# Two of the three copies of image 0's k in layer 1 are issued from GpSimd, and the output bias products stand ahead of layer 1's first tokens

**Trace summary.** One profiled execution on the slowest core, in us unless ns is written; L12 is line 12 of the kernel. 1 busy time (PEld: TensorE's weight loads), 2 busy tenths in 40 slices (PEclk: granted clock), 3 DMA queues, 4 the chain that ended last, 5 costly groups with the idle time before them and its releaser, 6 DMA issues.

```text
span 109.5 us, 2416 instructions; the slowest of 8 cores (107.8 to 109.5 us)
## 1 busy us (share of the span) xinstructions
PE 100.8 (92%) x936; PEld 85.3 (78%) x938; DVE 71.5 (65%) x193; ACT 55.9 (51%) x100; POOL 23.5 (21%) x34
## 2 busy tenths in 40 slices
PE   5998999969999999997999999999979979999980
PEld 2574499959898888776989997998969868888760
DVE  5878924678878998275250569088909685998480
ACT  7238485752675656223323066879634764657400
POOL 8990090000010222220000000305080720222200
PEclk9999999999999999999999999999999999999999
DMA  2797025658628988000000000053586510000003
GB/s 45 189 219 214 7 78 147 180 176 233 168 72 242 239 270 259 29 3 0 0 0 6 0 0 0 13 155 99 164 238 181 153 54 0 3 6 0 0 0 110
DMA packets 6950, 10.82 MB, mean 99 GB/s; under 512 B 843, under 2 KB 6109, under 8 KB 6940
## 3 DMA queue, kind: packets, MB, share of 16 engines
q1 hardware_dynamic: 6940, 10.68, 35.0%
HBM read 4.66 MB, written 0.30 MB: 45 GB/s over the span
## 4 chain that ended last, share of the span: by engine, by line
PE 61%; DVE 11%; ACT 7%; SPq 7%; issue 6%; DMA 4%; POOL 1%; DVEq 0%
PE bank_b L548 7%; SPq L398 7%; PE bank_c L569 7%; PE bank_b L537 6%; PE bank_b L512 5%; PE bank_b L475 4%; PE bank_a L526 4%; DMA q_aug<-rel 4%; PE bank_b L704 3%; PE bank_a L590 3%; PE bank_a L704 3%; PE bank_b L725 3%; ACT ln_sq L1154 2%; PE bank_c L526 2%; PE bank_a L580 2%
## 5 line engine op out<-in xcount | busy, mean ns | idle before, releaser
L1090 ACT ACTIVATE probs<-bank_b 98x784 f32<-98x784 f32 x24 | 19.8, 825 | 10.6 <-PE bank_b L548 10.6
L892 DVE TENSOR_REDUCE neg_max<-bank_a 98x2 fp32r<-98x392 f32 x32 | 16.9, 550 | 3.7 <-PE bank_a L526 3.6
L548 PE MATMUL bank_b<-ident_r,neg_max 98*98 98x196 f32 x96 | 17.5, 267 | 0.0
L1257 POOL TENSOR_TENSOR attn<-attn,sums 128x196 f32<-128x196 f32 x11 | 6.7, 606 | 41.2 <-DVE sums L910 41.2
L548 PEld LDWEIGHTS bank_b<-ident_r,neg_max 98*98 98x98 f32 x96 | 12.0, 164 | 3.5 <-issue 2.8
L537 PE MATMUL bank_b<-q_aug,k_aug 128*98 128x196 f32 x96 | 12.7, 255 | 0.0
L526 PE MATMUL bank_a<-k_aug,q_aug 128*98 128x196 f32 x64 | 11.0, 256 | 0.6 <-issue 0.6
L892 DVE TENSOR_REDUCE neg_max<-bank_c 98x2 fp32r<-98x392 f32 x16 | 8.8, 552 | 4.2 <-PE bank_c L526 4.1
L569 PE MATMUL bank_c<-probs,v_aug 128*32 128x196 f32 x192 | 10.5, 335 | 0.0
L537 PEld LDWEIGHTS bank_b<-q_aug,k_aug 128*98 128x98 f32 x96 | 10.5, 163 | 0.0
L512 PE MATMUL bank_b<-full,rel_w 128*84 128x56 f32 x112 | 10.0, 257 | 0.0
(11 more groups left out here) (130 smaller groups left out, 181.0 us busy)
## 6 DMA issues: line engine op xcount, KB each, us to landing
conv_w<-in_conv_w SPq DMA_DIRECT2D x3, 771.8 KB
q_aug<-rel SPq DMA_DIRECT2D x16, 128.6 KB
q_aug<-high SPq DMA_DIRECT2D x8, 147.0 KB
k_aug<-high SPq DMA_DIRECT2D x8, 147.0 KB
q_aug<-low SPq DMA_DIRECT2D x4, 147.0 KB
k_aug<-low SPq DMA_DIRECT2D x4, 147.0 KB
w_qkv<-in_w_qkv SPq DMA_DIRECT2D x1, 432.0 KB
w_o_all<-in_w_o SPq DMA_DIRECT2D x1, 384.0 KB
```

Source lines behind the costliest of these rows:

```text
L548: ins = mm(dst[:, :, z * HALF:(z + 1) * HALF], neg_max[:, i, n, z:z + 1].to_broadcast([HALF, HALF]), ident_r[:].unsqueeze(1).to_broadcast( ...
L892: v.tensor_reduce(neg_max[:, i, 2 * p + m], tile_a(use)[0:HALF, 0:2 * T].rearrange("p (z t) -> p z t", z=2), AX_X, ALU.max, negate=True).t ...
L1090: s.activation(probs[0:HALF, pair % PROBS].rearrange("p m z t -> p m (z t)"), tile_b(use)[0:HALF, :, 0:2 * T], ACT.Exp).then_inc(b_done_of ...
L1257: v.tensor_tensor(attn[:, i, q, 0:T], attn[:, i, q, 0:T], sums[:, q, 0:T], ALU.mult).then_inc(attn_ready, 1)
```

**Timings so far.**

| what | value |
|---|---|
| time, median of 3 | 111.47 us |
| profiled execution: its own time | 111.66 us |
| its span, slowest core (core 4) | 109.5 us |
| spans of the eight cores | 107.8, 108.4, 108.3, 108.8, 109.5, 108.5, 108.6, 108.3 us |
| busy PE / DVE / ACT / POOL | 100.8 / 71.5 / 55.9 / 23.5 us |
| copies and loads | q1 hardware_dynamic, 10.68 MB, 35.0% of 16 engines |
| granted TensorE clock | 0.996 to 1.000 of full speed |

**Computes.**

```python
x = x + L0(_gn(x), ...)
x = x + L1(_gn(x), ...)
# L1, per image, 12 heads of 16:
qkv = x @ w_qkv.T + b_qkv
q, k, v = (layer_norm(dwconv3x3(t, w_pool), g, b) for t in (q, k, v))
attn = einsum('bqc,bkc->bqk', q * scale, k) + rel_h[..., :, None] + rel_w[..., None, :]
o = softmax(attn) @ v + q
return o @ w_proj.T + b_proj
```

**Change tried.** The two copies of image 0's k in layer 1 to the places `SPREAD_Q[0]` (high) and `SPREAD_Q[1]` (low) are issued from the GpSimd queue, each with a semaphore of its own; TensorE waits for these beside the others. SyncE goes on with one copy of k and then with image 1. `output_bias` moves from behind the last "early" tokens to ahead of the first. The order of the group norm products of image 1 among the early tokens is changed by one place each.

```diff
         steps += [("project", 0, 1), ("project", 0, 2), ("project", 1, 0), ("mean", 0, 0), ("project", 1, 1), ("var", 0, 0),
-                  ("project", 1, 2), ("early", 0, 0), ("early", 1, 0), ("mean", 1, 0), ("early", 0, 1), ("var", 1, 0),
-                  ("early", 1, 1), ("biases", 0, 0)]
+                  ("project", 1, 2), ("biases", 0, 0), ("early", 0, 0), ("mean", 1, 0), ("early", 1, 0), ("var", 1, 0),
+                  ("early", 0, 1), ("early", 1, 1)]
...
+        pool_moved = [sem(f"pool_moved{n}") for n in range(2)]
...
+        def move(eng, tile, first, rows, src, i, landed=None):
+
+            end = first + STRIDE * (rows - 1) + 1
+            eng.dma_start(tile[first:end:STRIDE, :, i].bitcast(F32).rearrange("r l c t -> r l (c t)"),
+                         src[:, i].rearrange("p c t -> p (c t)")).then_inc(landed or aug_loaded[i], 16)
...
-            load_k_high(1, 0)
-            load_k_low(1, 0)
+            sp.wait_ge(k_high_ready, G + 1)
+            move(sp, k_aug, SPREAD_Q[2], HD, high[:, 1], 0)
             load_q_high(1, 1)
...
-                pe.wait_ge(aug_loaded[0], 16 * MOVES * (layer + 1))
+                pe.wait_ge(aug_loaded[0], 16 * (MOVES * (layer + 1) - 2 * layer))
+                if layer:
+                    pe.wait_ge(pool_moved[0], 16)
+                    pe.wait_ge(pool_moved[1], 16)
...
+            pool.wait_ge(k_high_ready, G + 1)
+            move(pool, k_aug, SPREAD_Q[0], HD, high[:, 1], 0, pool_moved[0])
+            pool.wait_ge(k_low_ready, G + 1)
+            move(pool, k_aug, SPREAD_Q[1], HD, low[:, 1], 0, pool_moved[1])
             pool.wait_ge(sq_ready, 6)
```

More of the change, by code:

```diff
@@ L393, in take_wait @@
                 sp.sem_inc(passed, 1)
[L395 to L399, removed]
             def load_q_high(layer, i):
@@ L403, in load_q_high @@
                 for n in range(2):
-                    move(q_aug, SPREAD_Q[n], HD, high[:, 0], i)
+                    move(sp, q_aug, SPREAD_Q[n], HD, high[:, 0], i)
             def load_q_low(layer, i):
                 sp.wait_ge(q_low_ready, 2 + layer * (i + 1))
-                move(q_aug, SPREAD_Q[2], HD, low[:, 0], i)
+                move(sp, q_aug, SPREAD_Q[2], HD, low[:, 0], i)
             def load_k_high(layer, i):
@@ L412, in load_k_high @@
                 for n in (0, 2):
-                    move(k_aug, SPREAD_Q[n], HD, high[:, 1], i)
+                    move(sp, k_aug, SPREAD_Q[n], HD, high[:, 1], i)
             def load_k_low(layer, i):
                 sp.wait_ge(k_low_ready, G * layer + i + 1)
-                move(k_aug, SPREAD_Q[1], HD, low[:, 1], i)
+                move(sp, k_aug, SPREAD_Q[1], HD, low[:, 1], i)
             def load_rel(layer, axis, i):
@@ L424, in load_rel @@
                         sp.wait_ge(rel_low_ready, 2 * layer + axis + 1)
-                    move(q_aug, STRIDE * REL_FIRST + SPREAD_REL[2 * axis + part], H, rel[:, 2 * axis + part], i)
+                    move(sp, q_aug, STRIDE * REL_FIRST + SPREAD_REL[2 * axis + part], H, rel[:, 2 * axis + part], i)
             sp.wait_ge(q_rows_cleared, 1)
```

**Estimate beforehand.** TensorE, busy 92% of the span, was taken to set the pace around both edits. Savings of 0.5 us (bias products) and 0.6 us (copies) from 111.47 us gave 110.4 us, range 109.8 to 112.0 us.

**Outcome.** The edit saved 0.58% of the run time.

| | before | after |
|---|---|---|
| time, median of 20 runs | 111.54 us | 110.97 us |
| lowest and highest of the 20 | 111.06, 112.84 us | 110.61, 112.94 us |
| ratio, with its 95% interval | | 0.9942 [0.9922, 0.9962] |
| profiled execution: own time, span | 111.66, 109.5 us (core 4) | 111.1, 109.0 us (core 3) |

What follows compares the result with a forecast made beforehand.

Steps and rivals of the forecast that it cites:

- The bias products, 0.5 us: Ahead of the first tokens, the products fill TensorE's 0.65 us gap, overrun it by about 0.45, and save 1.1 us later.
- The copies, 0.6 us: Before layer 1's attention, GpSimd's copies land as fast as SyncE's, so TensorE's 0.76 us idleness goes; 0.6 us expected.
- Image 1's wait, covered: Image 1's copies come 1.2 us sooner; TensorE's 0.7 us wait for them is on the slowest core, so mostly stays covered.
- The way to a slower kernel: GpSimd copies land 2 to 3 us later, layer 1's attention starts 1.5 us later, about 112.3 us; slower by over 1%: 0.16.

**Why the prediction was nearly right in its time and wrong in one of its two terms.**

The forecast was 110.4 us, 1.1 us under 111.47, made of 0.5 us from the bias products and 0.6 us from the copies. Measured were 110.97 us and a ratio of 0.9942 [0.9922, 0.9962], about 0.65 us. The likeliest class was taken to be faster by over 1% (0.46); it came out within 1%, which had 0.38. That the time came as near as it did is partly luck: the first term was 0.16 us too small, which made up for some of the second, of which nothing came.

**The bias products, 0.5 us: right, and the whole gain.** The step was that 1.1 us of products fill an idleness of 0.65 us ahead of the first tokens, overrun it by 0.45 us, and are gone later. They overran it by 0.37 us: the first tokens begin 1.14 us after VectorE's normalisation of image 0 starts, where they began 0.77 us after it. From there to image 1's tokens TensorE took 3.42 us in place of 4.42. Image 1's tokens followed 0.64 us sooner. They could do so only because their normalised input came sooner as well: VectorE had it done 4.71 us after the same event before, and 4.46 us now, since its mean product no longer stood behind eight token products, and the tokens begin at 4.56 us. No run moves the bias products without this reordering. The chain carried 0.66 us to the end of the residual products, TensorE's last work ahead of layer 1's attention, on all eight cores. With this edit alone the kernel's ratio was 0.9938 [0.9895, 0.998]. The main cause of the measured 0.65 us is this edit, the bias products together with the order of image 1's group norm products.

**The copies, 0.6 us: the step that failed.** The prediction supposed that GpSimd's copies land as fast as SyncE's, so that TensorE's own work sets the start and nearly all of 0.76 us of idleness goes. SyncE was in fact relieved, and the three issues were over some 1 us sooner. But TensorE's idle time ahead of the attention went from a median of 0.84 us to 0.98, and to 1.3 to 1.4 us on three cores: the last of the three copies landed no sooner than with the bias edit alone (30.2 to 30.7 us after VectorE's normalisation of image 0 begins, in place of 30.3). Between the bias edit alone and the whole change, the start of the attention is 0.16 us later. With the copy edit alone the ratio was 0.997 [0.9932, 1.0009], not told from none, and the attention began 0.18 us later from the same event. So the term is between nothing and a small loss. Two things account for the miss, and the runs separate them; a third stands behind both:

- The issuer, 0.4 to 0.5 us. With ScalarE as the issuer the idle time was 0.50 us in place of 0.98, and with image 1's copies held back 0.16 in place of 0.57. Only on half of the cores was one of GpSimd's copies the last to land. On the other four it was the copy that SyncE issued itself: begun 0.2 us before GpSimd's low copy, it landed 0.5 us after it. With ScalarE as the issuer SyncE's copy began at the same moment and landed some 0.4 us sooner. So the issuer of two copies also moves the third. GpSimd began the first issue 0.31 us after k's high part was done, ScalarE 0.03 us after it; and GpSimd's high copy landed 3.0 to 3.6 us after its issue began, ScalarE's 2.5 to 2.6. How the 0.4 us splits between the later issue and the slower landing was not tried. The Trainium skill ("DMA: Bandwidth & Descriptors", section "Latency and other measured facts") gives about 1 us to the first byte for copies issued by GpSimd and about 0.6 us for those of SyncE and ScalarE. No run here shows the first byte by itself; the sign agrees, and the difference in landing of the high copy, 3.1 against 2.5 us (medians), is somewhat over its 0.4 us.
- The copies of image 1, 0.4 us. Held back until image 0's had landed, they gave 0.34 to 0.41 us back whichever engine issued. With ScalarE issuing as well, the idle time was the 0.16 us that the forecast had left of 0.76 us. The prediction counted their coming sooner only as a gain. This cost is not one that the change brought: with all three copies on SyncE the hold brought 0.80 us down to 0.44. How crowded the DMA engines are ahead of the start can be read on core 3; the last two columns are the share and GB/s, the third from last the granted clock. Before, then after:

```profile
78.00:80.00 2.00, 2.00 (x18) 2.00 (x17) 1.63 (x4) 1.24 (x3) 0.17 (x1) 1.00 0.73 220
80.00:82.00 2.00, 1.15 (x10) 0.86 (x9) 0.00 (x0) 0.62 (x2) 1.79 (x3) 1.00 0.83 234
```

```profile
78.00:80.00 2.00, 2.00 (x18) 2.00 (x17) 1.42 (x3) 1.36 (x3) 0.41 (x1) 1.00 0.96 266
80.00:82.00 2.00, 0.85 (x8) 0.53 (x6) 0.00 (x0) 0.49 (x1) 1.76 (x4) 1.00 1.03 199
```

  From 80 to 82 us the share is 1.03 (packets of two queues overlap in the records) and 199 GB/s are moved, less than the 234 before at a share of 0.83. The Trainium skill ("DMA: Bandwidth & Descriptors", section "Queues, rings and completion order") says that each DMA engine takes turns between the queues that have work, a packet at a time. That fits a copy of SyncE's that begins first and lands last; the hold's 0.36 us within a single queue is not a matter of turns between queues.
- The three copies beside each other. With ScalarE issuing two of them and image 1 held back, the last issue began about 1.3 us earlier, counted from VectorE's normalisation of image 0, than with SyncE issuing all three and the same hold (26.0 us against 27.3, core 0), but the start was only 0.29 us earlier: from the last issue to TensorE's start 3.8 us passed in place of 2.9. An earlier issue is mostly paid for by a slower landing; whether by the second queue or by the copies' being closer together, no run tells.

**Image 1's wait, covered: right.** Image 1's copies were issued some 1.2 us sooner, as forecast. The 0.7 us for which TensorE waited for image 1's last copy was on one core of eight in the profile of before and on none after. There one issue of SyncE had taken some 2 us in place of 0.9. With the bias edit alone the wait was on no core either, so its absence is not to be credited to the copies.

**The way to a slower kernel** was a GpSimd copy that takes 2 to 3 us longer to land than one of SyncE's, which put the kernel at about 112.3 us (by its own terms, 1.5 us less 0.5 on 111.47, it would be 112.5). SyncE's low copy had landed 3.0 us after its issue began, GpSimd's took 3.6 to 4.5 us: 0.6 to 1.5 us longer, so the direction held and the size did not.

What stays open: why GpSimd's low copy took 4.4 to 4.5 us on three cores of the changed kernel and 3.6 to 4.0 on the other five.

**What to carry to other kernels.**

Moving work that is ready into an idle gap ahead of the critical chain paid nearly in full: 0.64 us, about the size of the 0.65 us gap that it filled. Read the gap and the event that ends it, and then the next event on which the chain depends: here image 1's normalised input, at 4.46 us, was only 0.1 us from setting the pace instead. When a wait ends with the landing of a copy, count from issue to landing, with what else is in flight, and not the issues: three issues some 1 us sooner gave nothing, since the last copy landed no sooner for it. When copies are spread over queues, use one whose landing time is known, and ask what the relieved queue sends next: here ScalarE, which had time, got 0.5 us more out of the same edit than GpSimd, by the traces' medians from VectorE's normalisation to the end (57.09 against 57.62 us). Its ratio, 0.9882 [0.9829, 0.9935], agrees with that, but its interval still overlaps that of the change.

**What the runs showed of the hardware that was not expected.**

Copies issued behind others in the same queue delay the earlier ones: with image 1's held back, TensorE started 2.9 us after the issue of the last copy of 147 KB began, in place of 3.2 us (core 0, 78.12 to 81.03 us against 77.69 to 80.89 us).

TensorE began some 0.35 us after the last landing where GpSimd's low copy was the last, and some 0.2 us after it where SyncE's was (on core 3 of the changed kernel 30.73 to 31.08 us after VectorE's normalisation, on core 0 30.51 to 30.70 us). Why was not tried.

A long wait of TensorE can cost more than itself. With image 1's copies held and GpSimd issuing, TensorE on core 0 waited 3.1 us, up to 91.58 us, and the granted clock then fell to 0.50, the 1.2 GHz level, before it came back; the granted clock is the third figure from the end of a row:

```profile
90.00:92.00 2.00, 0.42 (x5) 0.46 (x6) 0.00 (x0) 0.00 (x0) 0.00 (x0) 1.00 0.23 70
92.00:94.00 2.00, 2.00 (x25) 1.43 (x24) 0.57 (x1) 0.34 (x1) 0.00 (x0) 0.73 0.00 0
94.00:96.00 2.00, 2.00 (x14) 2.00 (x14) 1.77 (x6) 0.82 (x1) 0.18 (x1) 0.50 0.01 4
96.00:98.00 2.00, 2.00 (x27) 1.52 (x27) 1.25 (x3) 0.95 (x2) 0.42 (x1) 0.91 0.00 0
```

From its start layer 1's attention took 31.70 us on this core where it takes 26.98 in the change, 4.7 us more for 3.1 us of waiting. Core 4 of the same run waited 2.2 us, kept 0.997 on average, and took 29.27 us, 2.45 more than its 26.82.
